# Decoder layer: the last rounds of the slot cross-attention also prepare the feed-forward's weights and first tiles

**Trace summary.** The page is one execution under the profiler, slowest core; times in us unless marked ns, Lnnn a source line. Parts: engine busy times, 40 slices in busy tenths (PEclk is TensorE's granted clock), DMA queues, the critical chain, the costliest instruction groups (busy, mean ns, idle before and its releaser), DMA issues. The chain is left out here.

```text
span 817.5 us, 15388 instructions
## 1 busy us (share of the span) xinstructions
PE 733.5 (90%) x5396; PEld 613.1 (75%) x5396; DVE 555.9 (68%) x1242; ACT 447.4 (55%) x1107; POOL 266.9 (33%) x287
## 2 busy tenths in 40 slices
PE   4689899999977789999999989999999965699995
PEld 3467677777755578988988978889888854588784
DVE  3357777777865747567567657567567685699973
ACT  1234444544543465675675655666675753577863
POOL 5222233334331631121121130221120211577764
PEclk9699999999999999999999999999999986899999
DMA  5599998988963330002000010002000000000000
GB/s 163 153 271 284 288 269 257 259 239 232 280 180 96 110 72 1 1 2 76 2 0 1 25 56 1 1 1 64 14 0 1 2 1 0 0 8 21 14 21 32
DMA packets 86684, 71.45 MB, mean 87 GB/s; under 512 B 27151, under 2 KB 80715, under 8 KB 86603
## 3 DMA queue, kind: packets, MB, share of 16 engines
q1 hardware_dynamic: 69307, 59.54, 25.8%
q10 hardware_dynamic: 17296, 10.88, 4.5%
HBM read 41.43 MB, written 28.97 MB: 86 GB/s over the span
## 5 line engine op out<-in xcount | busy, mean ns | idle before, releaser
L595 POOL TENSOR_TENSOR soft<-soft,neg_top 112x448 f32<-112x448 f32 x64 | 59.6, 932 | 143.8 <-DVE neg_top L624 143.8
L1157 POOL TENSOR_TENSOR h_tail<-x_T,h_head 128x448 fp32r<-128x448 f32 x24 | 37.0, 1560 | 203.0 <-DVE x_T L1331 162.2
L515 ACT COPY prob_T<-pt_ps 112x448 f32<-112x448 f32 x64 | 34.2, 534 | 63.2 <-PE pt_ps L444 63.2
L389 PE MATMUL log_ps<-rhs,lhs 128*112 128x112 f32 x512 | 62.3, 265 | 4.7 <-DMA lhs<-p2c_scratch 4.7
L389 PEld LDWEIGHTS log_ps<-rhs,lhs 128*112 128x112 f32 x512 | 56.0, 180 | 6.6 <-DMA lhs<-p2c_scratch 5.3
L610 DVE COPY p2c_staged<-rel_ps 112x896 f32<-112x896 f32 x32 | 34.9, 1091 | 26.8 <-PE rel_ps L368 20.6
L522 ACT ACTIVATE soft<-soft 112x448 f32<-112x448 f32 x64 | 37.0, 578 | 25.7 <-issue 23.6
L529 ACT COPY c2p_staged<-rel_ps 112x896 f32<-112x896 f32 x32 | 29.0, 906 | 31.5 <-PE rel_ps L368 31.5
L620 DVE TENSOR_TENSOR soft<-log_ps,c2p 112x448 f32<-112x448 f32 x64 | 39.4, 616 | 9.9 <-PE log_ps L389 9.9
L1907 PE MATMUL sums_ps<-wdn_T,hq_T 128*128 128x256 f32 x168 | 41.6, 389 | 3.3 <-ACT hq_T L1691 2.0
L444 PE MATMUL pt_ps<-ident,soft 112*112 112x112 f32 x256 | 38.2, 272 | 3.8 <-ACT soft L522 2.3
(11 more groups left out here) (263 smaller groups left out, 2110.5 us busy)
## 6 DMA issues: line engine op xcount, KB each, us to landing
p2c_scratch<-p2c_staged SPq DMA_DIRECT2D x32, 392.0 KB, 3.8
ctx_rows<-in_ctx_dram SPq DMA_DIRECT2D x5, 1500.0 KB
lhs<-p2c_scratch SPq DMA_DIRECT2D x32, 224.0 KB, 3.9
c2p_scratch<-c2p_staged ACTq DMA_DIRECT2D x32, 168.0 KB, 4.6
c2p<-c2p_scratch SPq DMA_DIRECT2D x32, 168.0 KB, 3.5
c2p_scratch<-c2p_staged ACTq DMA_DIRECT2D x32, 128.0 KB, 3.7
c2p<-c2p_scratch SPq DMA_DIRECT2D x32, 128.0 KB, 3.5
q_scratch<-qk_T SPq DMA_DIRECT2D x8, 448.0 KB, 4.9
```

Source lines behind the costliest of these rows:

```text
L389: mm = pe.matmul(log_ps[0:S, q, i * S:(i + 1) * S], lhs[:, d, 4 * q + i], rhs[:, d, 4 * q + i], start=True, stop=True)
L595: pool.tensor_tensor(t, t, neg_top[:, v % 3, quad(q)].unsqueeze(2).broadcast_to([S, 4, S]), ALU.add).then_inc(s_sub, 1)
L1157: pool.tensor_tensor(h_tail[:, k], h[:, k], h_head[:, k], ALU.subtract).then_inc(s_ht, 1)
```

**Old kernel.**

- Time, median of 3: 824.59 us
- Profiled execution: its time, its span: 819.25 us, 817.5 us
- Mean granted TensorE clock: 0.968
- PE busy: 733.5 us (90%)
- DVE busy: 555.9 us (68%)
- ACT busy: 447.4 us (55%)
- POOL busy: 266.9 us (33%)

**Reference program.**

```python
# x [16,112,256], ctx [16,375,256]; LN has no weights
x = LN(x + relative_position_attention(x))
x = LN(x + slots(x, ctx))
x = LN(x + ffn(x))

def slots(h, P):                     # 3 iterations ("rounds"), no link between the 16 batches
    Pn = rmsnorm(P, input_norm_w);  k, v = Pn @ Wk.T, Pn @ Wv.T
    for _ in range(3):
        q = rmsnorm(h, slot_norm_w) @ Wq.T
        attn = softmax(q @ k.T * 256**-0.5, axis=slots)
        u = (attn / (attn.sum(-1) + 1e-6)) @ v
        r, z = sigmoid(parts of u @ wih.T + h @ whh.T + biases);  n = tanh(xn + r * hn)
        h = (1 - z) * n + z * h
    return h

def ffn(x):                          # q(): FP4 (E2M1) quantise and dequantise in blocks of 16
    g, y = q(x) @ q(w_gate).T, q(x) @ q(w_up).T      # w_gate, w_up [704,256]
    return q(silu(g) * y) @ q(w_down).T              # w_down [256,704]
```

**Modification.** The twelve rounds are written out one after another, with waits on constants. In the first round of group 3 and later the preparation of another context is left out. The context's slot 0, free by then, holds the heads and tails of the gate and up weights. `fill` puts nine pieces of work, three a round, into the last three rounds: piece 0 transposes the slots of tiles 0 and 1, pieces 1 to 8 transpose the weights into the bank of `mixed_ps`. ScalarE evicts each weight piece twice (head and a staged copy), and GpSimd subtracts the tails. The residual, norm and quantisation of tiles 0 and 1 are spread over the same rounds. The down weight is quantised in rounds 0, 1, 10 and 11. The feed-forward starts with these results present.

```diff
-        with eng.Fori(0, G // 2) as gg:
-            for c in range(2 * R):
-                one(6 * gg + c, 2 * gg + c // R, c // R, c % R, gg)
+        for rd in range(G * R):
+            one(rd, rd // R, rd // R % 2, rd % R)
+    LAST = (G - 1) * R
+    DOWN = (0, 1, 3 * G - 2, 3 * G - 1)
+    def slot(rd, c):
+        return SLOTS * (rd - LAST) + c
+    def slot_bank(c):
+        return x_ps[:, (1, 0, 1)[c]]
...
 # GpSimd
+            def weight_tail(n):
+                pool.wait_ge(s_fe, n + 2)
+                pool.tensor_tensor(front.chunk_of(front.wgu_tail, n), front.w_st[:, :], front.chunk_of(front.wgu_head, n),
+                                   ALU.subtract).then_inc(s_fw, 1)
...
-                prep.scale(pool, rd + 3, 1 - v, r, (3 * v + r + 1) % 2)
+                if rd < LAST:
+                    prep.scale(pool, rd + 3, 1 - v, r, (3 * v + r + 1) % 2)
+                elif rd == LAST:
+                    add_x()
+                    weight_tail(0)
+                else:
+                    weight_tail(slot(rd, -1) - 1)
+                    if rd == LAST + 1:
+                        norm_x()
+                    for c in range(2):
+                        weight_tail(slot(rd, c) - 1)
+                    if rd == LAST + 2:
+                        round_x()
+            all_rounds(one)
+            weight_tail(7)
...
 # ScalarE
+            def fill(rd, c):
+                s = slot(rd, c)
+                if s < 0:
+                    return
+                act.wait_ge(s_ft, s + 1)
+                if s == 0:
+                    act.copy(front.y2[:, :].rearrange("p u d -> p (u d)"), slot_bank(c)).then_inc(s_fe, 1)
+                else:
+                    act.copy(front.chunk_of(front.wgu_head, s - 1), slot_bank(c)[:, 0:CHUNK])
+                    after(act, s_fw, s)
+                    act.copy(front.w_st[:, :], slot_bank(c)[:, 0:CHUNK]).then_inc(s_fe, 1)
...
+                if rd < LAST:
+                    prep.square(act, rd + 3, 1 - v, r, (3 * v + r + 1) % 2, 1 + (g + 1) // 2)
+                if rd == LAST + 2:
+                    magic_x()
...
+                fill(rd, 0)
                 for k in range(KT):
                     act.wait_ge(s_r, 2 * rd + k + 1)
                     act.activation(tr[:, k], r_ps[:, k, 0:GT], ACT.Tanh, scale=0.5, bias=w.b_rz[:, k:k + 1]).then_inc(s_re, 1)
+                fill(rd, 1)
...
+                if rd < LAST:
+                    prep.turned(act, x_ps, rd + 3, 1 - v, r)
+                fill(rd, 2)
...
 # VectorE
                 weight_piece(rd, range(0, 4))
+                if rd == LAST + 1:
+                    stats_x()
+                if rd == LAST + 2:
+                    scaled_x()
...
 # TensorE
+            def fill(rd, c):
+                s = slot(rd, c)
+                if s < 0:
+                    return
+                bank = slot_bank(c)
+                if c == 2:
+                    pe.wait_ge(s_fe, s - 1)
+                else:
+                    pe.wait_ge(s_ul, GB * rd + c + 1)
+                if s == 0:
+                    for t in range(EARLY):
+                        for k in range(KT):
+                            mm = pe.transpose(bank[:, t * D + k * P:t * D + (k + 1) * P], x_T[:, k, t * P:(t + 1) * P], ident[:, :])
+                else:
+                    n = s - 1
+                    i, k, half = n // (2 * KT), n // 2 % KT, n % 2
+                    pe.wait_ge(s_qw, (QK + 1) * (4 * i + 2 * half + 4))
+                    for t in range(4):
+                        mm = pe.transpose(bank[:, t * WR:(t + 1) * WR], w_gu[:, i * WT + half * 4 + t, k * P:(k + 1) * P], ident[0:WR, 0:WR])
+                mm.then_inc(s_ft, 1)
...
                 gates(hz_ps[:, 1], w.gh, 3, h, True, False).then_inc(s_gh, 1)
+                fill(rd, 0)
                 pe.wait_ge(s_uh, GB * (rd + 1))
...
                     tails(r_ps[:, tile], w.gx, tile, u[1], True).then_inc(s_r, 1)
+                fill(rd, 1)
                 for k in range(KT):
                     gates(q_ps[:, k], w.gx, 4 + k, u, True, True).then_inc(s_xn, 1)
                 for k in range(KT):
                     gates(hz_ps[:, k], w.gx, 2 + k, u, False, True).then_inc(s_z, 1)
-                prep.turn(pe, x_ps, ident, rd + 3, 1 - v, r)
+                if rd < LAST:
+                    prep.turn(pe, x_ps, ident, rd + 3, 1 - v, r)
+                fill(rd, 2)
...
 # feed-forward: TensorE
-            turn_s(0)
-            for n in range(5):
-                weight_turn(n)
-            turn_s(1)
-            weight_turn(5)
-            weight_turn(6)
             turn_s(2)
-            weight_turn(7)
             turn_x(0)
             turn_s(3)
             turn_x(1)
```

More of the change, by code:

```diff
@@ L70, in decoder_kernel @@
             x_T = ctx.enter_context(nc.sbuf_tensor("x_T1", [P, KT, T], F32))
-            inner = ctx.enter_context(ExitStack())
-            w = SlotWeights(nc, inner)
-            prep = Context(nc, a, inner)
+            front = Front(nc, ctx)
+            w = SlotWeights(nc, ctx)
+            first = ctx.enter_context(ExitStack())
+            prep = Context(nc, a, ctx, first)
             join_and_fold(nc, a, ident, early, o_T, x_in, wo, bo, x_tok, x_T, w, prep, w_dn, P, NT)
-        with inner:
-            rounds(nc, a, ident, x_T, w, prep, w_gu, w_dn)
-        feed_forward(nc, ident, x_tok, x_T, w_gu, w_dn, out, P, NT)
+        first.close()
+        front.place_weights(nc, ctx)
+        rounds(nc, a, ident, x_tok, x_T, w, prep, front, w_gu, w_dn)
+        feed_forward(nc, ident, x_tok, x_T, front, w_dn, out, P, NT)
 def after(eng, sem, count):
     if not (isinstance(count, int) and count <= 0):
[L83 to L93, removed]
         eng.wait_ge(sem, count)
@@ L709, in __init__, with sb, place_weights, chunk_of @@
         self.ones = sb("ones_mat", [P, P])
+EARLY = 2
+XB = D // BLK
+STEP = 2.0 ** 22
+CHUNK = 4 * WR
+SLOTS = 3
+class Front:
+    def __init__(self, nc, ctx):
+        def sb(name, shape):
+            return ctx.enter_context(nc.sbuf_tensor(name, shape, F32))
+        self.nhalf = sb("ffn_neg_half", [P, 2])
+        self.shift = sb("round_shift", [P, 2])
+        self.y2 = sb("y2", [P, 2, D])
+        self.stat = sb("stats", [P, 2, 2, 6])
+        self.rs = sb("rstd", [P, 2, 2])
+        self.x_y = sb("x_scaled", [P, 2, D])
+        self.x_a = sb("x_abs", [P, 2, D])
+        self.x_m = sb("x_magic", [P, 2, D])
+        self.xq = sb("xq", [P, 2, D])
+    def place_weights(self, nc, ctx):
+        def sb(name, shape, dt=F32):
+            return ctx.enter_context(nc.sbuf_tensor(name, shape, dt))
+        self.wgu_head = sb("wgu_head", [P, KT, 2 * I_FF], F32R)
+        self.wgu_tail = sb("wgu_tail", [P, KT, 2 * I_FF], F32R)
+        self.w_st = sb("weights_staged", [P, CHUNK])
+        self.x_scale = sb("x_scale", [P, 2, XB])
+        self.x_amax = sb("x_amax", [P, 2, XB])
+        self.x_inv = sb("x_inv", [P, 2, XB])
+        self.mv = sb("mean_var", [P, 2, 2, 2])
+    def chunk_of(self, t, n):
+        i, k, half = n // (2 * KT), n // 2 % KT, n % 2
+        at = i * I_FF + half * CHUNK
+        return t[:, k, at:at + CHUNK]
 class Context:
-    def __init__(self, nc, a, ctx):
+    def __init__(self, nc, a, ctx, first):
         def sb(name, shape):
@@ L728, in __init__ @@
         self.nhalf = sb("neg_halves", [MP, CH])
+        rows, T = [MP, GB * MT, D + 1], [P, KT, GB * MT * MP]
+        last = sb("ctx_rows_1", rows), sb("ctx_T_1", T)
+        both = first.enter_context(nc.sbuf_tensor("ctx_rows_0", rows, F32)), first.enter_context(nc.sbuf_tensor("ctx_T_0", T, F32))
+        self.rows, self.T = [(both[i], last[i]) for i in range(2)]
         self.s_k = sem("ctx_constant")
@@ L758, in scale @@
         pool.wait_ge(self.s_crs, n + 1)
-        t = self.rows[:, v, k * CH:(k + 1) * CH, 0:D]
+        t = self.rows[v][:, k * CH:(k + 1) * CH, 0:D]
         pool.tensor_tensor(t, t, self.rstd[:, u].unsqueeze(2).broadcast_to([MP, CH, D]), ALU.mult).then_inc(self.s_cn, 1)
@@ L850, in _ @@
         def _(pool):
-            pool.memset(neg_half[:, :], -0.5).then_inc(s_c, 1)
-            pool.memset(w.ones[:, :], 1.0).then_inc(s_c, 1)
+            pool.memset(neg_half[:, :], -0.5).then_inc(prep.s_k, 1)
+            pool.memset(w.ones[:, :], 1.0).then_inc(prep.s_k, 1)
             pool.memset(prep.nhalf[:, :], -0.5).then_inc(prep.s_k, 1)
-            pool.memset(prep.rows[:, :, :, D:D + 1], 1.0).then_inc(prep.s_one, 1)
-            pool.wait_ge(prep.s_k, 1)
-            pool.wait_ge(s_c, 1)
+            for v in range(2):
+                pool.memset(prep.rows[v][:, :, D:D + 1], 1.0).then_inc(prep.s_one, 1)
+            pool.wait_ge(prep.s_k, 3)
             def power(t):
@@ L1033, in _, with rounds @@
                     prep.turn(pe, pair[1], ident, k, 0, k)
-def rounds(nc, a, ident, x_T, w, prep, w_gu, w_dn):
+def rounds(nc, a, ident, x_tok, x_T, w, prep, front, w_gu, w_dn):
     U_T = 264
+    LAST = (G - 1) * R
```

(109 more changed lines are left out.)

226 lines of the change are left out of this document (84 added, 142 removed).

**Forecast.** TensorE was taken to set the pace in the rounds, with a cold, latency-bound feed-forward start-up behind them. Minus 15.5 us there plus 2.7 us in the rounds gave minus 12.8 us: 811.8 us, range 806.5 to 816.

**Effect.** Faster: a run takes 1.3% less time than it did.

The changed kernel takes 813.05 us (median of 4 runs, 810.12 to 815.39), against 824.56 us before (median of 4, 821.59 to 826.96): a ratio of 0.9865, 95% interval 0.9832 to 0.9898. The forecast was 811.8 us. The profiled execution took 810.12 us, its span is 808.4 us.

A forecast was written before the change was run, and what follows sets the result against it.

The forecast's parts named there:

- minus 15.5 us at the start of the feed-forward: Feed-forward start-up to tile 2's transpose: 27.6 us before, about 12 us forecast, as weight transposes and tiles 0 and 1 leave.
- plus 2.7 us in the rounds: Last three rounds: transposes ahead of the z product, 0.7 us a round, plus 2.2; last weight tail on GpSimd, plus 0.5.
- nothing for writing out the loop: The twelve rounds: replacing the loop by written-out code was counted as zero.
- a gain of 13.5 us: Before the first gate-and-up product: 15.2 us become about 1.5 us, leaving two transposes (tile 2's slots, tile 0) and one copy.
- Two more microseconds: Feed-forward start-up: the last two of the minus 15.5 us, from the clock and shorter waits.
- the last weight tail at 0.5 us: End of the rounds: the last weight tail runs on GpSimd before the rounds may end, plus 0.5 us.
- The strongest way to the other side: Twelve rounds: instruction-fetch stalls or copies between ScalarE's tanhs add 1.4 us each, giving 828.6 us; chance of slower 0.03.

**Why the prediction was right, and which of its steps were not.**

The forecast was 811.8 us, 12.8 us less than before, out of minus 15.5 us at the start of the feed-forward, plus 2.7 us in the rounds, and nothing for writing out the loop. The kernel takes 813.05 us against 824.56 us, which is 11.5 us less (interval 8.4 to 13.9), and the traces give 9.5 us less between the first q_T eviction and tile 2's transpose. The direction and its main cause were right. The sizes of both terms were off, and two effects that the sum did not have cancelled each other; that the total came out so near is in part chance.

- **The main cause: the start-up in front of the feed-forward's pipeline.** From its first transpose to that of tile 2's quantised rows it was 27.6 us and is 14.9 us, a gain of 12.7 us. In the first 14.90 us of the start-up before, TensorE worked 5.41 us while VectorE was busy 12.97 us. The eight weight tails and the quantising of the first tiles shared VectorE's queue, and the first gate-and-up product needed the last of both, as the end of the chain in front of it shows:

```profile
676.75 0.87 DVE wgu_tail L1733 x2
677.62 0.34 DVE xq_tail L1827
...
678.09 0.66 PE xq_ps L1915 x2
```

  So neither move does it alone: with the weight pieces alone in the last rounds the stretch is 25.1 us and the kernel takes 821.57 us (822.67 us before, beside it); with the first two tiles alone it is 22.3 us and 819.07 us.
- **The size of that term was forecast too large: 15.5 us, measured 12.7.** The first gate-and-up product was to start 1.5 us behind the first transpose, a gain of 13.5 us; it starts at 3.1 us, a gain of 12.1. I had counted two transposes and one copy. In the chain stand also tile 2's add and statistics on VectorE (668.11 to 669.41 us), tile 0's tail behind them (0.34 us) and tile 1's transpose (0.66 us). Two more microseconds were to come from the clock and shorter waits; 0.6 came. TensorE was idle for 3.55 us at the stage boundary, and from 667.18 us to about 674 us its granted clock was 0.50, that is 1.2 of 2.4 GHz. The first products took 5.50 us there (6.07 us before), and the same products took 3.85 us (2.57 + 1.28) at full clock later. From the end of these products to tile 2's transpose it is 6.3 us in both kernels (684.82 to 691.12 before, 676.04 to 682.34 now): a ScalarE table load, the SiLU, the magic number and two GpSimd passes that the change doesn't touch. Moving tile 1's transpose behind the first product brought that product 1.25 us forward and tile 2's transpose only 0.35 us. The Trainium skill, TensorE: Matmul & The Clock Gate, section What's actually happening, says that the half-rate clock is the default state and that activity releases it; this trace agrees, as the 3.55 us without a matmul ended at clock 0.50.
- **The added work in the rounds was 2.7 us by forecast and is about 3.5 us.** With the loop written out in both and the operands at the same alignment, the last three rounds are 0.79, 1.17 and 1.55 us longer with the added work than without. The transposes are as cheap as forecast, 0.47 us for four of which part overlaps. What I had left out is that GpSimd's added work slows VectorE. I had priced the last weight tail at 0.5 us because it must be done before the rounds may end; in the changed kernel it ends a microsecond before VectorE does, but the two last updates of the state beside it took 1.77 us, where they took 1.16 us before. In the same round the two subtractions for h_minus_n took 2.20 us for two, where they took 1.19 us before, while GpSimd ran the rounding of the first tiles. The timeline of VectorE, then of GpSimd, in the changed kernel:

```profile
661.74 2.20 DVE L1481 TENSOR_TENSOR h_minus_n<-x_T,gate_n 128x448 f32<-128x448 f32 x2
665.18 1.77 DVE L1484 SCALAR_TENSOR_TENSOR x_T<-h_minus_n,gate_n 128x448 f32<-128x448 f32 x2
```

```profile
660.76 1.30 POOL L1218 TENSOR_TENSOR x_scaled<-x_scaled,x_magic 128x512 f32<-128x512 f32 x1
662.14 1.33 POOL L1220 TENSOR_TENSOR xq<-x_scaled,x_scale 128x512 f32<-128x512 f32 x1
665.01 0.93 POOL L1199 TENSOR_TENSOR wgu_tail<-weights_staged,wgu_head 128x352 fp32r<-128x352 f32 x1 [1.54 <-ACT weights_staged L1267]
```

  The Trainium skill, SBUF — State Buffer, section Who interferes with whom, states that a VectorE instruction with two SBUF inputs contends with a GpSimd instruction that reads SBUF; these rows agree in kind. Two other kernels take one of the two pieces of GpSimd's work away each. With only the tiles moved, and so no weight tails, the state's updates take 1.16 us. With only the weights moved, and so no rounding, the subtractions take 0.61 and 0.63 us, the updates beside the last tail 1.92 us, and the last round is as long as in the changed kernel (27.25 and 27.11 us from its q_T eviction to the first transpose). So the tail beside the updates weighs more than the rounding beside the subtractions. Of the 1.55 us of the last round, read side by side in the two kernels on multiples of 64 bytes, with and without the added work, 0.51 us is the gate behind the last z product coming later, 0.28 us more the updates starting later, 0.60 us the slower updates, and 0.16 us the passage into the feed-forward. The 0.79 and 1.17 us of the two rounds ahead are not taken apart.
- **Writing out the loop was forecast as nothing and is worth 3.6 us.** The round across the back edge was 33.18 us and others of its place in a group are 29.90 us; ScalarE and VectorE stood idle some 5 us there and waited for nothing that the trace shows. With only the loop written out the kernel takes 817.81 us against 822.67 us, and the eleven periods between q_T evictions sum to 3.58 us less. I had taken TensorE as the pace-setter of every round and had not looked at the edge.
- **Not foreseen at all: the products of the rounds became slower, about 2.9 us.** The new tensors moved the rounds' operands by 32 bytes off multiples of 64, and each 128x448 product takes 368 ns instead of 363, following every 0.205 us instead of 0.200. Moving one 4-byte tensor put them back and cut the eleven periods by 2.9 us; shifting only the four moving operands in a kernel without the change brought the slow pace back, and 3.5 us with it.
- **The strongest way to the other side** was twelve rounds stalled by their longer code, or delayed by the copies between ScalarE's tanhs, at 1.4 us each. The first did not happen: written out, the periods without the edge are within 0.24 us of the loop's. The copies can act in the last three rounds alone, and whatever they cost is part of the 3.5 us there.

The parts add up. From the first q_T eviction to the feed-forward's first transpose it was 365.31 us before; 361.88 us with only the loop written out (minus 3.4); 365.50 us with the whole change and the operands back on multiples of 64 bytes (plus 3.6); and it is 368.52 us in the changed kernel (plus 3.0). With minus 12.7 for the start-up this is minus 9.5 us, as read directly. The loop's gain paid for the operands' loss, and so a forecast that knew of neither came out near the time.

**What to carry to other kernels.**

Where a stage starts cold, list everything that its first product and the one after it wait for, by queue: moving one of two lists that share a queue gains little, as the other still ends last. A change that adds or moves buffers can shift every tensor behind them; when a hot group's mean moves by a few ns although its instructions are the same, look at where its operands start. Count a loop's back edge in the trace before calling it free. Work put on GpSimd because it is idle can still lengthen the VectorE instructions that it runs beside; look at what those are.

**What the runs showed of the hardware that was not expected.**

- **The start of the moving operand sets the pace of a float32r product.** 128x448 at granted clock 1.00: 363 ns and a step of 0.200 us with operands that start on a multiple of 64 bytes, 367 to 368 ns and 0.205 us with a start 32 bytes off. In the kernel that showed this, only the four moving operands were shifted; weights, outputs and instructions were held fixed. The Trainium skill, TensorE: Matmul & The Clock Gate, section Wait — 56ns, not 53.3ns?, gives N / 2.4 GHz + about 2.5 ns from the start of one back-to-back matmul to the next; from that, an estimate of 189 ns for 448 columns. The traces here have 200 and 205 ns, and they decide.
- **A loop's back edge can cost a round more than 3 us:** 33.18 us for a period that is 29.95 us written out, with ScalarE idle for 5.15 us and VectorE for 4.81 us and nothing in the trace that they wait for.
- **A GpSimd instruction lengthens a VectorE instruction beside it.** Two 128x448 updates with two inputs in SBUF took 1.77 us beside a 0.93 us GpSimd subtraction, 1.92 us in the kernel with only the weights moved, and 1.16 us where none ran beside them.
